# The attention's row maxima become two rows of the queries instead of a table product

### What is the reference?

```python
def masked_attn(q, k, v, valid_keys):
    scores = jnp.einsum('bhqd,bhkd->bhqk', q, k) / math.sqrt(HD)
    scores = jnp.where(valid_keys[:, None, None, :], scores, jnp.finfo(scores.dtype).min)
    return jnp.einsum('bhqk,bhkd->bhqd', jax.nn.softmax(scores, axis=-1), v)
...
tokens = tokens + merge_heads(masked_attn(q, k, v, valid)) @ out_w.T + out_b
...
attended = merge_heads(masked_attn(cq, ck, cv, svalid)) @ mha_out_w.T + mha_out_b
```

### Which lines change?

The cut of a group's maxima now has three columns per head: a one, the high part and the low part. They are turned by eight bf16 transposes into rows 96 to 98 of the two score banks, two heads into each bank. VectorE copies the first half and ScalarE the second half into rows 96 to 98 of the queries' operand (row 96 is written with the ones that it had). The keys' operand gets ones in rows 97 and 98, which are transposed and copied along with the others. The product of `scores_T` runs over 99 rows, and the product with `select`, the table and its load are gone. The diff, with declarations of semaphores, the table's making and load, and the first group's calls left out:

```diff
 ONE_COL, VW = 16, 17
 BIAS_SLOT = 6 * HD
 ROWS = BIAS_SLOT + 1
-SLOTS = ROWS + 1
+MAX_ROWS = ROWS + 2
+SLOTS = MAX_ROWS + 1
 GK = 4
 HALVES = KN // GK
...
 KT = [sb2("KT0", [P, H, C], BF16)[:]] + [
     spent(1, 2048 * i, 1, 2048)[:, 0].bitcast(BF16).rearrange("p (h c) -> p h c", h=H) for i in range(2)]
 eyeB = sb2("eyeB", [P, P], BF16)
-select = sb2("select", [P, 4, P], BF16)
 VS = [sb2(f"VS{b}", [P, NT, H * VW + HP - VW]) for b in range(OWN)]
 mx = sb2("mx", [P, 2, 4, NT])
-MB = sb2("MB", [P, 2, NT, 2, 4], BF16)
-MT_ = sb2("MT", [P, 2, C], BF16)
+MB = sb2("MB", [P, 2, NT, 4, 4], BF16)
 Pt = o2[:, 0].rearrange("p k t l -> p (k t l)").rearrange("p (s j t c) -> p s j t c", s=2, j=4, t=NT)
 Oh = sb2("Oh", [P, 2, C])
 orec = sb2("orec", [P, 2, NT * 4])
 film_qk, film_v = KRX[:].rearrange("p f t l -> p (f t l)"), Oh[:, 1]
+
+def maxima_rows(G, half):
+
+    t, g = divmod(G, 4)
+    h = 4 * g + 2 * half
+    return (QT[t % 2][BIAS_SLOT:MAX_ROWS, h:h + 2, :].rearrange("p h c -> p (h c)"),
+            ps[ST_BANKS[half]].bitcast(BF16)[BIAS_SLOT:MAX_ROWS, 0:2 * C])
 def diagonal(ct, k):
...
     nc.gpsimd.memset(value_heads(t)[:, :, :, ONE_COL:VW], 1.0).then_inc(pads_ok, 1)
 nc.gpsimd.memset(QB[:].rearrange("p f t h s -> p (f t h) s")[:, :, BIAS_SLOT:BIAS_SLOT + 1], 1.0).then_inc(kb_ok, 1)
-nc.gpsimd.memset(MT_[:], 0.0).then_inc(kb_ok, 1)
+nc.gpsimd.memset(MB[:].rearrange("p s t j e -> p (s t j e)"), 1.0).then_inc(kb_ok, 1)
+for kb in KBS:
+    nc.gpsimd.memset(kb[:].rearrange("p f t h s -> p (f t h) s")[:, :, ROWS:MAX_ROWS], 1.0).then_inc(kb_ok, 1)
 def rstd_of(b, n):
...
 def keys_out(n, g):
     act.wait_ge(*is_filled("k", n, g))
-    nc.scalar.activation(key_place(n)[0:ROWS, 4 * g:4 * g + 4, :].rearrange("p h c -> p (h c)"),
-                         bank_of("k", n, g).bitcast(BF16)[0:ROWS, :], ACT.Copy).then_inc(take("k", n, g), 1)
+    nc.scalar.activation(key_place(n)[0:MAX_ROWS, 4 * g:4 * g + 4, :].rearrange("p h c -> p (h c)"),
+                         bank_of("k", n, g).bitcast(BF16)[0:MAX_ROWS, :], ACT.Copy).then_inc(take("k", n, g), 1)
 def maxima_out(G):
-    act.wait_ge(mt_ps, G + 1)
-    nc.scalar.activation(MT_[0:8, G % 2, :], ps[ST_BANKS[0]][0:8, 0:C], ACT.Copy).then_inc(mt_ok, 1)
+    act.wait_ge(mt_ps, 2 * G + 2)
+    to, from_ = maxima_rows(G, 1)
+    nc.scalar.activation(to, from_, ACT.Copy).then_inc(mt_ok, 1)
 def exponents(G, j):
     act.wait_ge(ST_ps, 4 * G + j + 1)
...
         if kind == "k" and g == 0:
             pe.wait_ge(kbias_ok, n + 1)
     to = bank_of(kind, n, g).bitcast(BF16)
+    rows = MAX_ROWS if kind == "k" else ROWS
     for j in range(4):
         for tt in range(NT):
-            m = nc.tensor.transpose(to[0:ROWS, j * C + tt * P:j * C + (tt + 1) * P],
-                                    t[:, g // 2, tt, 4 * (g % 2) + j, 0:ROWS], eyeB[:])
+            m = nc.tensor.transpose(to[0:rows, j * C + tt * P:j * C + (tt + 1) * P],
+                                    t[:, g // 2, tt, 4 * (g % 2) + j, 0:rows], eyeB[:])
     end_job(m, kind, n, g)
 def scores(G, j):
...
                              key_place(t)[0:ROWS, h, :], start=True, stop=True)
     m.then_inc(S_ps, 1)
-def turn_maxima(G):
+def turn_maxima(G, half):
     pe.wait_ge(mp_ok, G + 1)
     if G:
-        pe.wait_ge(Pt_ok, 4 * G - 1)
-    for tt in range(NT):
-        m = nc.tensor.matmul(ps[ST_BANKS[0]][0:8, tt * P:(tt + 1) * P],
-                             MB[:, G % 2, tt].rearrange("p s j -> p (s j)"), eyeB[:],
-                             start=True, stop=True)
+        pe.wait_ge(Pt_ok, 4 * G - 1 + half)
+    to = ps[ST_BANKS[half]].bitcast(BF16)
+    for j in range(2):
+        for tt in range(NT):
+            m = nc.tensor.transpose(to[BIAS_SLOT:MAX_ROWS, j * C + tt * P:j * C + (tt + 1) * P],
+                                    MB[:, G % 2, tt, 2 * half + j, 0:3], eyeB[:])
     m.then_inc(mt_ps, 1)
 def scores_T(G, j):
...
     t, g = divmod(G, 4)
     n, h = 4 * G + j, 4 * g + j
     if j == 0:
-        pe.wait_ge(mt_ok, G + 1)
+        pe.wait_ge(mt_ok, 2 * G + 2)
     if n >= 2:
         pe.wait_ge(Pt_ok, n - 1)
     for kt in range(NT):
         to = ps[ST_BANKS[j % 2]][:, kt * C:(kt + 1) * C]
-        nc.tensor.matmul(to, key_place(t)[0:ROWS, h, kt * P:(kt + 1) * P],
-                         QT[t % 2][0:ROWS, h, :], start=True, stop=False)
-        m = nc.tensor.matmul(to, select[:, j, :], MT_[:, G % 2, :], start=False, stop=True)
+        m = nc.tensor.matmul(to, key_place(t)[0:MAX_ROWS, h, kt * P:(kt + 1) * P],
+                             QT[t % 2][0:MAX_ROWS, h, :], start=True, stop=True)
     m.then_inc(ST_ps, 1)
 def values(G):
...
 second_dots(0, 1)
 turn_pair(3)
 turn_pair(1)
-pe.wait_ge(kb_ok, 3)
-pe.wait_ge(sel_in, 16)
+pe.wait_ge(kb_ok, 5)
 for kind in "qk":
     turn_parts(kind, 0, 0)
 pe.wait_ge(pair_ok, 3)
...
     both_parts(t + 1, 1)
     score_pair(G + 1, 2)
 elif not last:
-    turn_maxima(G + 1)
+    turn_maxima(G + 1, 0)
+if parts_beside(G):
+    turn_maxima(G + 1, 1)
 for n, heads_ in parts_beside(G):
     both_parts(n, heads_)
 if t and g == 0:
     turn_attended(t - 1)
 if early(G + 2) and not to_next(G):
     score_pair(G + 2, 0)
+if not last and not to_next(G) and not parts_beside(G):
+    turn_maxima(G + 1, 1)
 if G == 0:
     both_parts(0, 3)
     pe.wait_ge(score_in, NT * (KN - VECTOR_K) + 1)
...
     queries_and_keys(1, 1)
 values(G)
 if to_next(G):
-    turn_maxima(G + 1)
+    turn_maxima(G + 1, 0)
+    turn_maxima(G + 1, 1)
     score_pair(G + 2, 0)
 if G == 2:
     self_values(1)
...
 def first_keys_out(n):
     dve.wait_ge(*is_filled("k", n, 0))
-    nc.vector.tensor_copy(key_place(n)[0:ROWS, 0:4, :].rearrange("p h c -> p (h c)"),
-                          bank_of("k", n, 0).bitcast(BF16)[0:ROWS, :]).then_inc(take("k", n, 0), 1)
+    nc.vector.tensor_copy(key_place(n)[0:MAX_ROWS, 0:4, :].rearrange("p h c -> p (h c)"),
+                          bank_of("k", n, 0).bitcast(BF16)[0:MAX_ROWS, :]).then_inc(take("k", n, 0), 1)
 def maxima(G, j):
     dve.wait_ge(S_ps, 4 * G + j + 1)
...
     m = mx[:, G % 2].rearrange("p j t -> p t j")
     dve.wait_ge(max_ok, 4 * G + 4)
-    nc.vector.tensor_copy(MB[:, G % 2, :, 0, :], m).then_inc(mp1_ok, 1)
+    high, low = MB[:, G % 2, :, :, 1], MB[:, G % 2, :, :, 2]
+    if G == 0:
+        dve.wait_ge(kb_ok, 5)
+    nc.vector.tensor_copy(high, m).then_inc(mp1_ok, 1)
     dve.wait_ge(mp1_ok, G + 1)
-    nc.vector.tensor_tensor(MB[:, G % 2, :, 1, :], m, MB[:, G % 2, :, 0, :], ALU.subtract).then_inc(mp_ok, 1)
+    nc.vector.tensor_tensor(low, m, high, ALU.subtract).then_inc(mp_ok, 1)
+
+def first_maxima_out(G):
+    dve.wait_ge(mt_ps, 2 * G + 1)
+    to, from_ = maxima_rows(G, 0)
+    nc.vector.tensor_copy(to, from_).then_inc(mt_ok, 1)
 def divide(G):
     t, g = divmod(G, 4)
...
     cut_maxima(G + 1)
 if G == 0:
     queries_out(0, 2)
+    first_maxima_out(1)
     reciprocals(1)
     weigh(1)
 if G == 1:
     first_norm()
 if G:
     divide(G - 1)
+    if not to_next(G) and not last:
+        first_maxima_out(G + 1)
 if t in (1, 2) and g == 2:
     for hf in range(2):
         rest("q", t + 1, hf)
...
         maxima(G + 1, j)
     cut_maxima(G + 1)
     queries_out(t + 1, 1)
+    first_maxima_out(G + 1)
 for n, heads_ in parts_beside(G):
     queries_out(n, heads_)
 if t in (1, 2) and g == 2:
```

More of the change, by code:

```diff
@@ L72, in rope @@
         return np.concatenate([np.tile(t, (1, H)) * 0.25, np.tile(t, (1, H))], axis=1)
-    select = np.zeros((P, 4, P))
-    for j in range(4):
-        select[[j, 4 + j], j] = 1.0
     out = {"t_Fh": F[:, :P], "t_FTh": F.T[:P], "t_W": W, "t_taps": taps, "t_avg": avg, "t_eye": np.eye(P),
-           "t_cos": rope(c16), "t_sin": rope(s16), "t_select": select}
+           "t_cos": rope(c16), "t_sin": rope(s16)}
     return {n: np.ascontiguousarray(a.astype(np.float32)) for n, a in out.items()}
@@ L983, in build @@
             OT = XT
-            rope_in, sel_in, down_in, out_done = (sem2(n) for n in ("rope_in", "sel_in", "down_in", "out_done"))
+            rope_in, down_in, out_done = (sem2(n) for n in ("rope_in", "down_in", "out_done"))
             kbias_ok, wtok_ok = sem2("kbias_ok"), sem2("wtok_ok")
@@ L1136, in _ @@
             def _(pool):
-                pool.dma_start(select[:], d["t_select"]).then_inc(sel_in, 16)
                 for t in VS:
@@ L1710, in _ @@
                 second_dots(3)
-                turn_maxima(0)
+                turn_maxima(0, 0)
+                turn_maxima(0, 1)
                 for kind in "qk":
@@ L2134, in _ @@
                 third_parts("k", 0, 1)
+                first_maxima_out(0)
                 second_dots(7)
```

### What does the profiler show before the change?

One profiled execution on the slowest core, in us unless ns is written; L12 is line 12 of the kernel. 1 busy time (PEld: TensorE's weight loads), 2 busy tenths in 40 slices (PEclk: granted clock), 3 DMA queues, 4 the chain that ended last, 5 costly groups with the idle time before them and its releaser, 6 DMA issues.

```text
span 434.2 us, 6146 instructions; the slowest of 8 cores (424.4 to 434.2 us)
## 1 busy us (share of the span) xinstructions
PE 367.0 (85%) x2220; PEld 288.4 (66%) x2220; DVE 315.8 (73%) x654; ACT 274.2 (63%) x465; POOL 187.7 (43%) x148
## 2 busy tenths in 40 slices
PE   1779699888988888979977888789878889799997
PEld 0569587666766666757776656567555666588885
DVE  5469289999999999998697979657764854325322
ACT  3742659999999999996374446546545554423331
POOL 0099679999999999853103205100050000101000
PEclk9989999999999999998897999999988999988888
DMA  7969400000000000000700000000000000000000
GB/s 163 322 184 283 155 0 2 0 2 1 0 1 2 0 2 0 1 2 13 242 0 1 2 2 0 2 2 2 2 0 1 2 2 2 0 2 0 24 2 24
DMA packets 7393, 15.63 MB, mean 36 GB/s; under 512 B 1700, under 2 KB 4804, under 8 KB 6724
## 3 DMA queue, kind: packets, MB, share of 16 engines
q1 hardware_dynamic: 5124, 8.41, 6.4%
q0 software_dynamic: 1664, 6.70, 5.3%
q10 hardware_dynamic: 576, 0.14, 0.2%
HBM read 14.85 MB, written 0.52 MB: 35 GB/s over the span
## 4 chain that ended last, share of the span: by engine, by line
PE 33%; DVE 13%; ACT 4%; issue 3%; DVEq 0%
PE bank L1617 8%; DVE mx L1994 5%; PE bank L179 5%; PE bank L1631 4%; PE bank L1546 3%; PE bank L1493 3%; PE bank L1507 2%; PE bank L1601 2%; DVE oT L1983 2%; PE bank L1674 1%; PE bank L1532 1%; PE bank L1464 1%; PE bank L1450 1%; PE bank L1534 1%; DVE MB L2001 1%
## 5 line engine op out<-in xcount | busy, mean ns | idle before, releaser
L633 PE MATMUL bank<-D,Fw 128*128 128x256 f32 x256 | 62.6, 387 | 13.1 <-ACT od L498 11.9
L409 POOL TENSOR_TENSOR y<-y,o 128x1024 f32<-128x1024 f32 x28 | 66.6, 2380 | 3.0 <-ACT y L503 2.6
L633 PEld LDWEIGHTS bank<-D,Fw 128*128 128x128 f32 x256 | 46.3, 190 | 28.7 <-issue 23.5
L397 POOL TENSOR_TENSOR Fw<-Fh,wT 128x1024 f32<-128x1024 f32 x32 | 61.5, 1925 | 4.9 <-PE bank L639 3.0
L639 PE MATMUL bank<-D,Fw 128*128 128x256 f32 x256 | 61.5, 383 | 1.6 <-DVE so L847 1.1
L1149 POOL TENSOR_TENSOR rstd<-mse,mhalf 128x2 f32<-128x2 f32 x6 | 4.3, 722 | 128.2 <-DVE mse L2074 70.3
L639 PEld LDWEIGHTS bank<-D,Fw 128*128 128x128 f32 x256 | 47.8, 190 | 11.7 <-DVE so L847 5.6
L1296 ACT ACTIVATE o<-bank 128x512 f32<-128x512 f32 x64 | 37.6, 595 | 26.1 <-PE bank L1534 23.9
L513 ACT ACTIVATE y<-y 128x2048 f32<-128x2048 f32 x28 | 53.3, 1904 | 0.0
L1994 DVE TENSOR_REDUCE mx<-bank 128x2 f32<-128x512 f32 x64 | 41.2, 684 | 13.2 <-PE bank L1507 12.5
L829 DVE SCALAR_TENSOR_TENSOR y<-bank,q_half,od 128x1024 f32<-128x1024 f32 x32 | 40.8, 1274 | 8.8 <-PE bank L639 8.8
(11 more groups left out here) (311 smaller groups left out, 747.0 us busy)
## 6 DMA issues: line engine op xcount, KB each, us to landing
o<-in_xT SPq DMA_DIRECT2D x3, 1024.0 KB, 14.3
w_gu<-in_gu_wT POOLq DMA_DIRECT2D x1, 2048.0 KB, 16.6
o<-in_xT SPq DMA_DIRECT2D x2, 512.0 KB, 7.1
w_down<-in_down_wT SPq DMA_DIRECT2D x1, 1024.0 KB, 11.9
w_min<-in_mha_in_wT POOLq DMA_DIRECT2D x1, 768.0 KB, 6.0
w_qkv<-in_qkv_wT POOLq DMA_DIRECT2D x1, 768.0 KB, 10.0
y<-in_film_wT SPq DMA_DIRECT2D x1, 512.0 KB, 13.1
src<-in_fside POOLq DMA_DIRECT2D x2, 256.0 KB, 6.4
```

What stands on the lines that cost most here:

```text
L397: nc.gpsimd.tensor_tensor(Fw[:, n % FILTERS], Fh[:].unsqueeze(2).broadcast_to([P, NT, GK, P]), wT[:, :, k0:k0 + GK, b].unsqueeze(3).broadc ...
L409: nc.gpsimd.tensor_tensor(o_place(n, 1).rearrange("p (k c) -> p k c", k=GK), y[:, 1, n % RING, :].rearrange("p (k c) -> p k c", k=GK), XT[ ...
L633: m = nc.tensor.matmul(odd_bank[:, k * C:(k + 1) * C], Fw[:, n % FILTERS, 1, k, :], D[:, b, 1, :], start=True, stop=True)
```

### How fast was the old version?

| what | value |
|---|---|
| time, median of 3 runs | 434.84 us (434.44 to 443.38) |
| the profiled execution's own time | 436.03 us |
| its span, slowest of the 8 cores | 434.2 us (424.4 to 434.2) |
| PE (TensorE matmul) busy | 367.0 us, 85% of the span, 2220 instructions |
| DVE (VectorE) busy | 315.8 us, 73% |
| ACT (ScalarE) busy | 274.2 us, 63% |
| window 280 to 295 us, in the attentions: PE, DVE, ACT busy | 13.22, 9.14, 6.97 us of 15.00 |
| window 370 to 434 us, the feed-forward: PE, DVE, ACT busy | 59.34, 20.72, 18.86 us of 64.00 |

### What was predicted before the run?

No engine was taken as full; a chain through TensorE, ScalarE and VectorE bounds each group of four heads. Removal gave -2.9 and -2.0 us, additions +4.2, +1.2 and +1.4 us: +1.9 us, so 436.7 us, 8 in 10 between 431 and 441 us.

### Faster or slower?

Run time went up by 1.6%.

The changed kernel takes 441.38 us (median of 4 runs) against 434.84 us: the ratio is 1.0165, with a 95% interval of 1.0111 to 1.0219. It is 1.7% slower, 6.5 us.

The account below looks back on a forecast made before the run.

Parts of the forecast that it names:

- The removed products only free slots: TensorE's 128 table products, 0.11 us each: 0.22 us in each of 13 groups, 0.66 us in three; -2.9 and -2.0 us.
- The turn grows by 0.32 us: TensorE's turn of the maxima goes from two products, 0.27 us, to eight transposes, 0.59 us: +4.2 us over 13 groups.
- The wait for the fourth exponent: Second half of TensorE's turn waits for ScalarE's fourth exponent, delaying query and key parts in six groups: +1.2 us.
- VectorE's copy takes 0.34 us: VectorE's new copy of 512 columns, on the path in the four groups of the first attention: +1.4 us.
- ScalarE's copy of 0.6 us: ScalarE's copy grows to about 0.6 us, mostly beside the products with the values; no term in the sum.
- The sum at full clock, +1.9 us: All terms over the head groups: -2.9 - 2.0 + 4.2 + 1.2 + 1.4 = +1.9 us, so 436.7 us.
- The way to a slower end: In-order VectorE and ScalarE queues stall; ScalarE's 0.6 us joins the chain in 16 groups: +9.6 us; over 2% slower 0.08.

### Why was the prediction wrong?

The prediction was 436.7 us with a range of 431 to 441 us and 85% for a change within 2%; measured were 441.38 us, 1.7% slower: within the 2%, but outside the range. **The slowdown has two causes of about equal size: TensorE's clock, for which the prediction had no term, and the new turn and copies, which cost more than the removed products gave back.** The attention heads are worked in 16 groups of four. In the profiled executions the 15 stretches from one group to the next took 127.15 us before and 133.67 us after, in the mean of the eight cores. Of these 6.5 us the change costs 3.3 to 3.7 us by itself, compared stretch by stretch where the clock was alike; the other 3 us or so go with the clock. That share is a difference, not a run of its own. A straight line through all 218 core spans of the kernel before gives 3.6 us for 0.01 of mean clock, and so about 3 us for 0.96 to 0.952 as well.

The 128 table products were TensorE work that fitted beside ScalarE's exponents and VectorE's maxima. Without them TensorE waited longer ahead of the turn of group 2's maxima, 2.40 us in place of 1.66 us. There its granted clock fell from 1.00 to 0.50 (2.4 to 1.2 GHz) on all eight cores, where it had fallen on four, and the 16 products behind the wait took 5.3 to 6.7 us in place of 3.72 us. It is shown from both sides. With the products taken out of the kernel before, and nothing else of the change, it got slower, ratio 1.0090 (1.0057 to 1.0124), at a mean clock of 0.935 instead of 0.96. With 20 products of zeros put into that one gap of the changed kernel the 16 products took 3.72 us on all eight cores, and the middle core span (the median span of the cores of all runs, without those whose mean clock lay under 0.923) fell from 435.7 to 431.4 us; these two spans are from different sets of runs, between which that of the kernel before differed by up to 1.6 us.

The Trainium skill states it (TensorE: Matmul & The Clock Gate, Part 1): "the default state is throttled, and activity releases the throttle". The traces agree: in the changed kernel the clock fell behind the idle 2.40 us, and with the gap filled it stayed at 1.00.

Step by step:

- *The removed products only free slots, 2.9 us as the lead-in of 13 groups and 2.0 us in three groups that lead into the next attention.* This is the step that failed, in two ways. It priced the removed work by slots at full clock and had no term for what the work did for the clock, about 3 us. And the slots earned less. With the products alone removed from the kernel before, eight groups at full clock (5 to 8 and 11 to 14, counted from 0) got 1.2 us shorter in all, where the same terms give 3.1 us (8 x 0.22 and 2 x 0.66). Groups 5, 6, 8, 11 and 12 moved by 0.01 to 0.08 us. In groups 5, 6 and 11 VectorE has its own work right ahead of the maxima, as the 0.88 us of queries for the next attention in group 6, and in groups 8 and 12 the four maxima run back to back (2.54 us): scores that come earlier only wait for it. In the changed kernel the slots were worth more: against the same kernel with zeros in the place of the products, groups 2 to 15 were 4.0 us shorter, where the forecast for all groups was 4.9 us.
- *The turn grows by 0.32 us.* Right: eight transposes took 0.61 us, two products had taken 0.27 us.
- *The wait for the fourth exponent costs 0.2 us in six groups, 1.2 us.* It came in two of the six, 0.18 us in group 4 and 0.46 us in group 13. In groups 5, 8, 9 and 12 the eight transposes ran in one piece, and these groups grew by 0.32 to 0.35 us, the turn alone. A wait of 0.84 us stood in group 2 of the first attention, where the prediction had none. In group 13 ScalarE copies a 128x512 tile (L1252) ahead of the exponent, and the group grows by 0.70 us. Timeline of the changed kernel, core 1, group 13, where the second half of the turn and the queries' transposes stand behind the exponent:

```profile
361.17 0.60 ACT L1252 ACTIVATE QKr<-bank 128x512 f32<-128x512 f32 x1 [0.33 <-PE bank L1454]
...
361.56 0.39 PE L1524 MATMUL bank<-eyeB,MB 128*3 128x128 bf16 x4 [0.43 <-DVE MB L2016]
...
361.66 0.59 ACT L1300 ACTIVATE o<-bank 128x512 f32<-128x512 f32 x1
362.03 0.43 DVE L2021 COPY oT<-bank 3x512 bf16<-3x512 bf16 x1
362.40 0.38 PE L1524 MATMUL bank<-eyeB,MB 128*3 128x128 bf16 x4 [0.46 <-ACT o L1300]
...
362.71 0.65 PE L1498 MATMUL bank<-eyeB,QB 128*97 128x128 bf16 x8
```

- *VectorE's copy takes 0.34 us, on the path in the first attention.* It took 0.43 us, 0.09 us more than half of a copy of 1024 columns. It was on the path there, as far as is known: with both halves turned into one bank and ScalarE copying all, which takes away this copy and the wait for the fourth exponent together, groups 2 and 3 took 12.41 us in place of 13.40 us. Later nothing was gained by it: 67.48 against 67.27 us over the eight groups named above.
- *ScalarE's copy of 0.6 us lies mostly beside the products with the values.* Its size is right (590 ns). In groups 6 and 10 it stands ahead of the parts of the next queries and of the values' own copy, and these groups grew by 0.82 and 0.74 us; after group 6 the next group gave 0.57 us back. With ScalarE copying all 1024 columns, 0.43 us more, the two grew by another 0.42 and 0.43 us. ScalarE in group 6, kernel before, core 3:

```profile
294.45 0.37 ACT L1288 ACTIVATE MT<-bank 8x256 bf16<-8x256 f32 x1
294.73 1.56 ACT L1272 ACTIVATE QB<-QKF 128x768 bf16<-128x768 f32 x2
296.20 0.36 ACT L1301 ACTIVATE Oh<-bank 128x256 f32<-128x256 f32 x1
```

and the changed kernel, core 1, where the copy waits 1.12 us for the second half of the turn:

```profile
303.87 0.59 ACT L1292 ACTIVATE oT<-bank 3x512 bf16<-3x512 bf16 x1 [1.12 <-PE bank L1524]
304.48 1.58 ACT L1275 ACTIVATE QB<-QKF 128x768 bf16<-128x768 f32 x2
306.08 0.38 ACT L1305 ACTIVATE Oh<-bank 128x256 f32<-128x256 f32 x1
```

- *The sum at full clock, +1.9 us.* Measured as 3.3 to 3.7 us over 15 groups. (The 13 groups of the first terms and the four of the first attention make 17 of 16; with 12 the sum is +1.8 us.) The added terms came out near: 6.8 us were forecast for the turn, the wait and VectorE's copy, and with zeros kept in the place of the products the new turn and copies cost 7.1 us in groups 2 to 15. There is some luck in that sum, as the wait and the copy on their own did not come out so. The removal earned 4.0 us instead of 4.9 us. So of the 4.7 us by which the forecast missed, 1.4 to 1.8 us are in the sizes, and about 3 us are the clock, which isn't in the sum. That the same turn and copies cost 4.7 us with zeros and 3.1 us without in the eight groups is unexplained in its parts.
- *The way to a slower end, ScalarE's copy on the chain in all 16 groups, 444.4 us.* It was not that: only groups 6 and 10 show it.

### What carries over to other kernels?

Before work is taken off an engine whose clock follows its activity, look at which engine sets the pace around it: where another one does, the work was free, and its removal may cost the clock of what comes next. Read the granted clock in short windows on every core, before and after; where it falls to 0.50, look for the wait that stands ahead of it. And compare core spans at the same clock before a difference in the slowest core is put down to an instruction.

### What was not expected of the hardware?

- Idle work made a kernel faster: 20 products without use (2.35 us of TensorE time in a gap) took the kernel before to a ratio of 0.9937 (0.9906 to 0.9969), and the 16 products behind the gap took 3.72 us on all eight cores, where four of eight had taken 5.8 to 6.4 us. Two groups of heads 65 to 80 us later gained more: the clock stayed at 1.00 there too, and they took 17.2 us in place of 20.1 us.
- Cores that run the same program differ in whether the clock falls at a place: in one run of the changed kernel with zeros in group 1, five cores took 3.72 us for the 16 products and three took about 6.7 us.
- In the profile before, the feed-forward ran at a granted clock of 0.87 (370 to 400 us) and 0.81 (400 to 430 us) on core 0, much the same on core 1, and at 1.00 and 0.95 on core 3. The spans of cores 0 and 1 were 434.2 and 433.1 us, those of the others 424.4 to 429.8 us. In the profile after cores 2 and 3 ran at 0.81 from 44 to 203 us, and cores 0 and 1 of the same die at 0.99 and 1.00.
